# Second layer's expert blocks of 384 slots, written out, and the token rows scattered inside the expert stage

## The diff under test

The blocks of layer 2 have 384 slots, so 17 to 24 of them can be needed. All blocks of both layers are written out, without a loop; those of layer 2 past the 17th are conditional. The number of blocks of an expert is counted by comparing its load with the multiples of 384 instead of a shift. In both layers the scatter's calls move from the router stage to the start of the expert stage; the first block's weights go to the buffer that doesn't hold the tokens, and are loaded and split while the scatter runs, and the first block's rows are loaded once it has landed.

```diff
-B1 = 256
+B1 = 384
@@ router_stage
-        slot = sb("slot", [P, 2, NT], I32)
+        slot = g.slot
...
+                sp.wait_ge(s_z, 16 * (-(-(trash // P) // 16)))
...
             pool.iota(rtok_i[:], [[P, NT]], base=trash, channel_multiplier=1).then_inc(s_io, 1)
-            pool.wait_ge(s_slot, 1)
-            if which == 0:
-                pool.wait_ge(s_z, 16 * (-(-(trash // P) // 16)))
-            n = 0
-            for k in range(which + 1):
-                for t in range(NT):
-                    pool.indirect_dma_start(g.XB, bass.IndirectOffsetOnAxis(slot[:, k, t:t + 1], axis=0), tokens[:, t, :], None).then_inc(s_sc, 16)
-                    n += 16
-            pool.wait_ge(s_sc, n)
...
-                step(dve.tensor_scalar(nblk_i[:], run[:, NT - 1, :], float(B1 - 1), None, ALU.add))
-                step(dve.tensor_scalar(nblk_i[:], nblk_i[:], B1.bit_length() - 1, None, ALU.arith_shift_right))
-                step(dve.tensor_copy(nblk[:], nblk_i[:]))
+                step(dve.tensor_scalar(fills[:], g.iota[:, 0:MOST], float(B1), None, ALU.mult))
+                step(dve.tensor_tensor(over[:], bcast(run[:, NT - 1, :], 2, MOST), bcast(fills[:], 1, NE), ALU.is_gt))
+                step(dve.tensor_reduce(nblk[:], over[:], AX.X, ALU.add))
@@ experts_stage
-        for free in (g.Y, g.Z):
+        tokens, spare = (g.Y, g.Z) if which == 0 else (g.Z, g.Y)
+        for free in (spare, tokens):
...
-            sure = NB - 2 if which == 0 else NB1_MIN // 8 * 8
             used = None if which == 0 else eng.value_load(g.blk_used[0:1, 0:1], min_val=0, max_val=NB1)
-            turn = 3 if which == 0 else 4
-            with eng.Fori(0, sure // 2 // turn) as j:
-                for m in range(turn):
-                    i = j * turn + m
-                    body(i * 2, i, 0, False)
-                    body(i * 2 + 1, i, 1, False)
-            for n in range(sure, NB):
+            for n in range(NB):
...
+                first = isinstance(n, int) and n == 0
+                if not first:
+                    rows()
                 sp.wait_ge(s_w1l, n * NG + NG)
                 sp.dma_start(w1[par], W1[bass.ds(e, 1)].rearrange("a (k p) f -> p (a k) f", p=P)).then_inc(s_w1[par], 16)
                 sp.wait_ge(s_w2l, n * NG + NG)
                 sp.dma_start(w2[par], W2[bass.ds(e, 1)].rearrange("a (c p) d -> p (a c) d", p=P)).then_inc(s_w2[par], 16)
+                if first:
+
+                    sp.wait_ge(s_sc, SCATTERED)
+                    rows()
...
+            for k in range(which + 1):
+                for t in range(NT):
+                    pool.indirect_dma_start(g.XB, bass.IndirectOffsetOnAxis(g.slot[:, k, t:t + 1], axis=0), tokens[:, t, :], None).then_inc(s_sc, 16)
             for par in range(2):
                 pool.dma_start(g.scrap[par:par + 1, :], g.zrow[0:1, :]).then_inc(s_yst[par], 16)
             rounds(pool, store)
...
             e0 = expert(dve, 0)
+            for j in range(NG):
+                split_w1(0, 0, j)
             for part in range(3):
                 split_x(0, 0, part, e0)
-            for j in range(NG):
-                split_w1(0, 0, j)
             rounds(dve, results)
```

More of the change, by code:

```diff
@@ L1344, in _ @@
             n = 0
-            for r in range(0, trash // P, 16):
-                sp.dma_start(rows[:, r:r + 16, :], bcast(g.zrow[:], 1, 16)).then_inc(s_out, 16)
+            for r in range(0, trash // P, 12):
+                sp.dma_start(rows[:, r:r + 12, :], bcast(g.zrow[:], 1, 12)).then_inc(s_out, 16)
                 n += 16
@@ L1731, in router_stage @@
         rtok = sb("rtok", [P, NT]); rtok_i = sb("rtok_i", [P, NT], I32)
-        nblk = sb("nblk", [P, NE]); nblk_i = sb("nblk_i", [P, NE], I32); ends = sb("ends", [P, NE]); onesr = sb("onesr", [P, NT])
+        MOST = -(-N // B1)
+        nblk = sb("nblk", [P, NE]); fills = sb("fills", [P, MOST]); over = sb("over", [P, NE, MOST]); ends = sb("ends", [P, NE]); onesr = sb("onesr", [P, NT])
         start = sb("start", [P, NE]); blk = sb("blk", [1, NB1, NE]); blkn = sb("blkn", [1, NB1])
-        slot = sb("slot", [P, 2, NT], I32)
+        slot = g.slot
         ps_t = [ctx.enter_context(nc.psum_tensor(f"{pre}t{k}", [P, 512], F32)) for k in range(4)]
@@ L1741, in router_stage @@
         s_e = g.sem(pre + "exp"); s_ex = g.sem(pre + "exped"); s_oh = g.sem(pre + "onehot"); s_pp = g.sem(pre + "prefix")
-        s_slot = g.sem(pre + "slot"); s_sc = g.sem(pre + "scatter"); s_z = g.sem(pre + "zeroed"); s_io = g.sem(pre + "iota")
+        s_z = g.sem(pre + "zeroed"); s_io = g.sem(pre + "iota")
         block = ctx.enter_context(nc.Block())
-        tokens = g.Y if which == 0 else g.Z
         @block.sync
@@ L1902, in _ @@
                 step(dve.tensor_scalar(rtok[:], rtok[:], float(NP), None, ALU.add))
-            dve.sem_inc(s_slot, 1)
 def experts_stage(nc, g, which):
@@ L1951, in experts_stage @@
         s_py = g.sem(pre + "py")
-        s_turn = g.sem(pre + "turn")
+        s_turn = g.sem(pre + "turn"); s_sc = g.sem(pre + "scattered")
+        SCATTERED = 16 * NT * (which + 1)
         block = ctx.enter_context(nc.Block())
         def rounds(eng, body, ahead=0):
-            sure = NB - 2 if which == 0 else NB1_MIN // 8 * 8
             used = None if which == 0 else eng.value_load(g.blk_used[0:1, 0:1], min_val=0, max_val=NB1)
-            turn = 3 if which == 0 else 4
-            with eng.Fori(0, sure // 2 // turn) as j:
-                for m in range(turn):
-                    i = j * turn + m
-                    body(i * 2, i, 0, False)
-                    body(i * 2 + 1, i, 1, False)
-            for n in range(sure, NB):
+            for n in range(NB):
                 if which == 0 or n < NB1_MIN + ahead:
@@ L1985, in load, with rows @@
                 e = expert(sp, n)
-                sp.wait_ge(s_tr, n + 1)
-                sp.dma_start(xb[par], g.XB[bass.ds(n * B, B), :].rearrange("(s p) d -> p s d", p=P)).then_inc(s_xb[par], 16)
+                def rows():
+                    sp.wait_ge(s_tr, n + 1)
+                    sp.dma_start(xb[par], g.XB[bass.ds(n * B, B), :].rearrange("(s p) d -> p s d", p=P)).then_inc(s_xb[par], 16)
+                first = isinstance(n, int) and n == 0
+                if not first:
+                    rows()
                 sp.wait_ge(s_w1l, n * NG + NG)
@@ L2399, in build @@
         g.ln_mean, g.ln_var, g.ln_r, g.ln_t1, g.ln_t2, g.ln_s = (sb(f"ln_{n}", [P, NT]) for n in ("mean", "var", "r", "t1", "t2", "s"))
-        g.wgt = sb("wgt", [P, 2, NT]); g.gslot = sb("gslot", [P, 2, NT], I32); g.blk_expert = sb("blk_expert", [1, NB1], I32)
+        g.wgt = sb("wgt", [P, 2, NT]); g.gslot = sb("gslot", [P, 2, NT], I32); g.slot = sb("slot", [P, 2, NT], I32); g.blk_expert = sb("blk_expert", [1, NB1], I32)
         g.blk_used = sb("blk_used", [1, 1], I32)
```

## What the kernel has to compute

```python
# layer 1: top 1 of 8 experts, capacity ceil(1.25 * 3125 / 8), relu, F = 1024
buf  = zeros((E, C, D)).at[idx, pos_safe].set(x, mode='drop')
hmid = relu(einsum('ecd,edf->ecf', buf, w1) + b1[:, None, :])
ybuf = einsum('ecf,efd->ecd', hmid, w2) + b2[:, None, :]
y    = ybuf[idx, pos_g] * (prb * kept)[:, None]
# layer 2: top 2 of 8 experts, no capacity, exact gelu, H = 1024
xe   = xn[None] * ln_g[:, None, :] + ln_b[:, None, :]
h    = gelu(einsum('end,edh->enh', xe, W1) + b1[:, None, :])
y    = einsum('enh,ehd->end', h, W2) + b2[:, None, :]
out  = (weights[:, :, None] * take(y, top_idx)).sum(1)
```

## Baseline

| | |
|---|---|
| measured | 3018.44 us, median of 3 (3014.19 to 3020.1) |
| profiled execution | 3018.6 us, its span 3016.6 us |
| busy over the span | PE 57%, DVE 50%, ACT 31%, POOL 46% |
| mean granted clock of TensorE | 0.682 of full speed |
| second layer's weight loads | 60 of 1 MB: 30 pairs, one pair for a block ahead |
| second products' matmuls (each of three kinds) | 720: 8 blocks x 32 in layer 1, 29 x 16 in layer 2 |
| layer 1: first expert matmul | 843.7 us |
| layer 2: first and last matmul of a block | 2503.7 us, about 2925 us |

### One profiled run, no edit

How to read it: one execution, slowest core, us unless ns; L and a number is a source line. 1 busy time by engine, 2 the same in 40 slices (tenths; PEclk the granted TensorE clock), 3 DMA queues, 4 the chain that set the end, 5 groups by cost and what they waited for, 6 DMA issues and landing times. The chain is left out here.

```text
span 3016.6 us, 36862 instructions
## 1 busy us (share of the span) xinstructions
PE 1716.8 (57%) x9758; PEld 1186.2 (39%) x9758; DVE 1518.4 (50%) x4439; ACT 925.0 (31%) x2310; POOL 1401.2 (46%) x1479
## 2 busy tenths in 40 slices
PE   3466666662389709935765664344444307898970
PEld 2233333321378607813433332111111107888860
DVE  4466666658156485523333332232333406787863
ACT  1233333332155304421211112010111006776750
POOL 0577777720300130067777774777777260000016
PEclk9655555555589859957787876555555558999995
DMA  3344444422153113544455547433333125454544
GB/s 107 100 110 111 111 110 111 110 78 68 49 184 126 51 59 131 191 146 146 147 161 159 157 150 261 144 105 106 106 105 105 45 87 206 171 201 162 198 135 122
DMA packets 249611, 386.93 MB, mean 128 GB/s; under 512 B 48364, under 2 KB 191394, under 8 KB 249113
## 3 DMA queue, kind: packets, MB, share of 16 engines
q0 software_dynamic: 70704, 196.84, 22.4%
q1 hardware_dynamic: 178680, 187.49, 18.7%
HBM read 285.37 MB, written 99.46 MB: 128 GB/s over the span
## 5 line engine op out<-in xcount | busy, mean ns | idle before, releaser
L712 POOL DMA_INDIRECT ga_ring<-h_table,srcI x416 | 406.5, 977 | 221.8 <-issue 221.8
L1330 POOL DMA_INDIRECT le_ring<-rel_table,relI x416 | 393.5, 946 | 156.4 <-issue 156.4
L1081 POOL DMA_INDIRECT ep_ring<-rel_table,relI x416 | 398.1, 957 | 144.8 <-issue 141.5
L1238 DVE TENSOR_TENSOR ACC<-ACC,ep_B 128x64 f32 x416 | 92.3, 222 | 343.8 <-PE ep_B L1185 290.0
L1548 DVE TENSOR_TENSOR ACC<-ACC,le_B 128x64 f32 x416 | 92.3, 222 | 333.9 <-PE le_B L1444 282.5
L1430 PE MATMUL le_A<-le_ring,le_hot 128*32 128x256 f32 x832 | 112.3, 633 | 231.9 <-DMA le_ring<-rel_table,relI 192.4
L2041 PE MATMUL ex_py<-ex_w_lo,ex_h_hi 128*128 128x256 f32 x720 | 213.3, 296 | 15.9 <-DVE ex_h_lo L2160 15.0
L1175 PE MATMUL ep_A<-ep_ring,ep_hot 128*32 128x256 f32 x832 | 88.6, 507 | 219.1 <-DMA ep_ring<-rel_table,relI 195.0
L2041 PE MATMUL ex_ph<-ex_x_lo,ex_w_hi 128*128 128x256 f32 (+1 forms) x592 | 189.7, 320 | 34.9 <-ACT ex_h_hi L2106 14.8
L2105 ACT ACTIVATE ex_hT<-ex_ph,ex_b1c 128x256 f32<-128x256 f32 (+1 forms) x296 | 154.4, 521 | 170.3 <-PE ex_ph L2043 169.6
L2042 PE MATMUL ex_py<-ex_w_hi,ex_h_lo 128*128 128x256 f32 x720 | 204.3, 284 | 0.0
(11 more groups left out here) (379 smaller groups left out, 4475.9 us busy)
## 6 DMA issues: line engine op xcount, KB each, us to landing
Y<-in_L_ffn_W SPq DMA_DIRECT2D x30, 1024.0 KB
Z<-in_L_ffn_W SPq DMA_DIRECT2D x30, 1024.0 KB
rel_table<-rg_rows SPq DMA_DIRECT2D x25, 1024.0 KB
rel_table<-Z SPq DMA_DIRECT2D x25, 1024.0 KB
slots_in<-zrow SPq DMA_DIRECT2D x6, 2048.0 KB, 10.7
Y<-in_L_ffn_w SPq DMA_DIRECT2D x8, 1024.0 KB
Z<-in_L_ffn_w SPq DMA_DIRECT2D x8, 1024.0 KB
ga_ring<-h_table,srcI POOLq DMA_INDIRECT x416
```

The lines of the kernel that those rows point to most:

```text
L712: pool.indirect_dma_start(ring[:, k, :], None, g.Htab, bass.IndirectOffsetOnAxis(g.srcI[:, tile:tile + 1], axis=0)).then_inc(s_g[k // CK], 16)
L1081: pool.indirect_dma_start(ring[:, k, :], None, table, bass.IndirectOffsetOnAxis(g.relI[:, tile:tile + 1], axis=0)).then_inc(s_g[k // 4], 16)
L1238: dve.tensor_tensor(acc, acc, b[:, :, j * WIN:(j + 1) * WIN], ALU.add).then_inc(s_acc, 1)
L1330: pool.indirect_dma_start(ring[:, k, :], None, table, bass.IndirectOffsetOnAxis(g.relI[:, tile:tile + 1], axis=0)).then_inc(s_g[k // 4], 16)
```

## Forecast, written ahead of the run

TensorE was taken to bound the second layer's expert stage. From 3018.4 us, 53 came off for that stage and 7 for the moved scatter in both layers, giving 2958 us, range 2937 to 2985.

## Timing with the edit

Faster: a run takes 2.2% less time than it did.

The changed kernel takes 2951.48 us (median of 4, 2950.69 to 2952.78) against 3018.16 us (median of 4, 3014.19 to 3020.1): a ratio of 0.9781, 95% interval 0.9764 to 0.9798, 66.7 us less. The prediction was 2958 us.

A forecast was written before the change was run, and what follows sets the result against it.

The forecast's parts named there:

- 53 us of 60: Second layer's expert stage: 369 us instead of 422, 53 us less, the loop edges among them.
- the moved scatter: Start of both layers' expert stages: weights and constants load and split underneath, saving 4.5 us in the second, 2.5 in the first.
- The forecast's mechanism for the blocks: Second layer's expert stage: TensorE bounds it; weight splits come less often, leaving VectorE and ScalarE more room.
- 20.5 blocks: Second layer: if each expert wastes half a block, 384 slots need 20.3 blocks, so 20 or 21, instead of 29.
- 18 with small waits: Second layer, one block of 384: 8.3 + 8.6 us, 17.5 with 6 transposes, about 18 with small waits.
- 369 us: Second layer's expert stage after the change: 20.5 blocks at 18 us each, instead of 422 us.
- The 0.173 us for a matmul of 384 columns: TensorE, first matmuls of a 384 block: about 0.173 us each, from 0.120 for 256 columns and 0.226 for 512.
- Loop edges: Second layer's expert loop: "issue" waits of 5.8 us at most, 18.6 us in all, counted within the 53 us.
- a stage boundary of 7 us: Between router and expert stage: about 7 us that moves ahead of the scatter, limiting the gain from moving it.

## Afterwards

### Why the prediction was right, and which of its terms were off

**The direction, the range and the place.** The kernel was forecast at 2958 us (2937 to 2985) and took 2951.5, from 3018.2. The forecast put 53 us of 60 on the second layer's expert stage; from its first to its last matmul the traces show 420.9 us before and 365.6 after, 55.3 less.

**The main cause** is the size of the blocks. With blocks of 384 alone, loop and scatter as they were, the kernel took 2972.0 us beside 3017.1, 45 of the 67 us. The rest is 7.1 us for writing the blocks out (2964.9 us with both) and 13.4 us for the moved scatter. The forecast's mechanism for the blocks held: TensorE bounds the stage, and the splits of weights, coming less often, hold it up less.

**Why larger blocks are faster.** It is not that TensorE has less to multiply. At the full clock two matmuls of 256 columns start 0.120 us apart, two of 384 columns 0.174 us (medians of the starts in the traces); 29 blocks of 96 of the first kind are 334 us, 20 blocks of 48 of the second and 72 of the first 340. What shrank is what each block brings with it. The next expert's weights are split on ScalarE and VectorE, 29 times or 20 times. With blocks of 256 written out, VectorE was busy 83% and TensorE waited 15.3 us for the low part of the hidden values, which VectorE makes; with the splits cut to 16 columns of 256 it waited 0.5 us, and the stage fell from 400.1 to 378.8 us. That run took work off VectorE and ScalarE at once, so it doesn't tell which of the two held TensorE up. With 384 TensorE doesn't wait for the low part at all, with VectorE still 75% busy. A second wait, 12.8 us for ScalarE's high part, once at each block's edge, didn't move with the splits (12.8 us again), but it is 6.7 us with 20 edges. Between the light splits and blocks of 384 lie 13.2 us (378.8 to 365.6): a cost of each block that the splits don't set. These waits are 6 us of it; the rest was not separated by a run.

**The number of blocks and the time of one.** 20.5 blocks were guessed from half a block wasted for each expert; 20 were used. For one, 17.5 us by the distances of matmul starts, and 18 with small waits; the steady stretches show 699 matmuls in 100 us, 18.0 us, and first to last matmul over 20 blocks is 18.3. That the stage came so near its 369 us is in part luck: half a block too many, and 0.3 us too little for each. The 0.173 us for a matmul of 384 columns, worked out between the 256 and the 512 of the first layer, came out at 0.174. The Trainium skill, "TensorE: Matmul & The Clock Gate", section "Wait — 56ns, not 53.3ns?", gives columns over 2.4 GHz and 2.5 ns once warm, an estimate of 0.109 and 0.163 us; the traces of this kernel, whose matmuls each load new weights, show about 0.01 us more in both, and the measurement decides.

**Loop edges.** The forecast had them among the 53 us without a price of their own, with 18.6 us of "issue" waits. Those were eight waits of the weight loads; TensorE's matmuls had 11.3 us of them, at two edges. An edge costs more than its wait: the stage with blocks of 256 fell from 420.9 to 400.1 us when it was written out, 10.4 us for each of two edges. TensorE stands 5.6 us, waits 1.1 us more for a table load on ScalarE, and works 7.6 us at 1.2 GHz, which lose 3.8: 10.5 us. With blocks of 384 the loop has one edge, and writing out took 6.0 us off the stage. So the two parts overlap: the size alone already removed one edge.

**The term that was mis-sized: the moved scatter.** The forecast gave 4.5 us in the second layer and 2.5 in the first, because it charged a stage boundary of 7 us ahead of the scatter. From the router's first operation to the first expert matmul the traces show 103.5 to 93.6 us in the second layer and 108.8 to 100.9 in the first, 9.9 and 7.9 us. In the second layer the larger block alone lengthened this stretch by 1.7 us (105.2 us), so the moved scatter itself took 11.5 us off it (105.1 us with size and written-out blocks, 93.6 with the scatter moved too). The boundary cost 1.35 us: the scatter starts 1.7 us after the router's last operation, before 0.3 us after it. The gap that looks like 7 us lies in the second layer of the kernel before between the start of the last scatter call (2480.8 us) and the next stage's first transfer (2488.3 us), and three things fill it. The rows land 2.4 us after that start. Then GpSimd's queue runs a DRAIN, an instruction at a stage's end, for 4.1 us; and some 1 us is the barrier's. The landing did not go away: the first block's rows are loaded 2.4 us after the start of the last call now too. What went from this place is the DRAIN: 0.24 us at the router stage's end after the change, 4.1 and 2.1 us before it (50 and 25 scatter calls).

**What wasn't foreseen: a longer end.** From the last matmul to the first gather of the results the second layer now takes 13.7 us, before 9.5; in the first layer 10.4 and 8.4. The three parts share it in the second layer: 10.9 us with the size alone, 12.1 with the blocks written out as well, 13.7 with the scatter moved. In the first layer only the moved scatter lengthens it (8.2 to 10.4 us). The traces show two things there. The DRAIN has moved to this end: it takes 2.9 us in the first layer, before 0.9, and 5.9 in the second, before 2.6. And TensorE's queue jumps over the unused conditional blocks, 3.1 to 3.3 us for each of the last three, where the kernel before has two of 3.4 us; with the blocks written out and the scatter in the router stage these jumps end last, at 2887.2 us, and the DRAIN at 2884.6. With the scatter moved the DRAIN ends last, at 2865.7 us, and the jumps at 2864.3. So the first layer's 2.0 us are the DRAIN's, and the second layer's 4.2 come from both. This is read from the traces; no run changes the DRAIN or the jumps alone.

The ledger from the two traces: 7.9 + 9.9 for the starts, 55.3 for the second layer's blocks with their loop edges, less 0.6 for the first layer's blocks, 2.0 and 4.2 for the two ends: 66.3 us, of 66.7 measured.

### What to carry to other kernels

When a block brings work that doesn't depend on its size (here the weights' splits on VectorE and ScalarE), count that work per block against TensorE's time per block: an engine busy 83% beside one that should be full already costs waits. Price a loop edge by what follows it too: a gap of 5.6 us was 10 us with the table load and the lower clock behind it. And before a stage boundary is given a price, look what fills the gap that was read for it: of 7.5 us here, 2.4 were the landing of the last rows, which stayed, 4.1 a DRAIN of GpSimd's queue, which moved to the end of another stage, and only some 1 us the barrier.

### What the runs showed that wasn't expected

A loop's return in a long body cost TensorE 5.4 to 5.6 us of "issue" in each of three cases, with 256 and with 384 slots; its queue spends 6.1 to 6.2 us on the branch, and 0.08 us on the same branch where it isn't taken. The jumps over the unused blocks of 384 took it up to 3.4 us each. GpSimd's DRAIN at the end of a stage took 2.1 us after 25 scatter calls, 4.1 us after 50, and 0.24 us with none. The wait at a block's edge for the high part, 0.44 us each with blocks of 256, didn't change when VectorE went from 83% to 58% busy and ScalarE from 77% to 58%. And loading 2 MB of weights beside the 50 scatter calls left their pace alone: 63.0 us from the first call to the last, before 62.5.
